# A fused transformer layer on one core: TensorE's transposes of the probabilities, moved behind the other matmuls of the same slot

**Trace summary.** One profiled execution on the slowest core, in us unless ns is written; L12 is line 12 of the kernel. 1 busy time (PEld: TensorE's weight loads), 2 busy tenths in 40 slices (PEclk: granted clock), 3 DMA queues, 4 the chain that ended last, 5 costly groups with the idle time before them and its releaser, 6 DMA issues.

```text
span 3840.4 us, 76848 instructions
## 1 busy us (share of the span) xinstructions
PE 3188.9 (83%) x21879; PEld 2597.5 (68%) x21879; DVE 2560.6 (67%) x5119; ACT 1934.1 (50%) x4782; POOL 1765.6 (46%) x1960
## 2 busy tenths in 40 slices
PE   1588888888889888888888888988888888988865
PEld 1466667776777667777677676777667777767654
DVE  6344556767666777677676676667767667676767
ACT  1355555555555445555555555555555554555431
POOL 3344544445444544544444454444444454445431
PEclk8799999999999999999999989999999999999987
DMA  5333442223333333223322333323332333332320
GB/s 202 80 96 87 110 113 78 73 78 104 96 83 93 82 94 96 80 74 107 101 75 77 91 89 102 93 78 84 97 96 75 82 101 98 83 85 80 89 73 17
DMA packets 226593, 345.15 MB, mean 90 GB/s; under 512 B 56656, under 2 KB 101712, under 8 KB 226384
## 3 DMA queue, kind: packets, MB, share of 16 engines
q1 hardware_dynamic: 226384, 342.60, 32.5%
HBM read 112.73 MB, written 25.17 MB: 36 GB/s over the span
## 4 chain that ended last, share of the span: by engine, by line
PE 47%; DVE 26%; issue 12%; POOL 5%; ACT 4%; SPq 3%; DMA 1%; DVEq 1%; ACTq 1%; POOLq 0%
PE ps L719 9%; PE ps L736 8%; PE ps L616 8%; PE ps L618 7%; PE ps L617 7%; DVE nmax L1018 7%; DVE rot L984 4%; PE ps L703 4%; PE ps L704 4%; POOL arena L1177 2%; DVE fstats L939 2%; ACT arena L877 2%; DVE h L949 2%; DVE qtmp L1055 1%; DVE qtmp L947 1%
## 5 line engine op out<-in xcount | busy, mean ns | idle before, releaser
L1177 POOL TENSOR_SCALAR arena<-arena,rinv 128x128 f32<-128x128 f32 (+7 forms) x1029 | 775.7, 754 | 1764.5 <-DVE rinv L1026 1763.1
L854 ACT ACTIVATE arena<-ps,nmax 128x128 f32<-128x128 f32 (+7 forms) x1029 | 765.7, 744 | 1400.0 <-DVE nmax L1018 1394.8
L1018 DVE TENSOR_REDUCE nmax<-ps 128x1 f32<-128x128 f32 (+7 forms) x1029 | 770.5, 749 | 549.7 <-PE ps L706 542.2
L719 PE MATMUL ps<-identf,arena 128*128 128x128 f32 x4612 | 744.4, 287 | 233.3 <-POOL arena L1177 125.7
L877 ACT COPY arena<-ps 128x512 f32<-128x512 f32 (+3 forms) x1539 | 693.4, 485 | 122.4 <-PE ps L736 91.4
L719 PEld LDWEIGHTS ps<-identf,arena 128*128 128x128 f32 x4612 | 506.7, 144 | 334.9 <-issue 162.5
L703 PE MATMUL ps<-kh,qs 128*128 128x384 f32 (+5 forms) x1541 | 567.9, 370 | 105.5 <-ACT v L830 70.6
L736 PE MATMUL ps<-arena,v 128*64 128x256 f32 (+1 forms) x5120 | 555.6, 363 | 0.0
L704 PE MATMUL ps<-kl,qs 128*128 128x384 f32 (+5 forms) x1541 | 538.6, 351 | 0.0
L736 PEld LDWEIGHTS ps<-arena,v 128*64 128x64 f32 x5120 | 345.2, 137 | 165.6 <-issue 0.5
L1163 POOL TENSOR_TENSOR rot<-rot 128x512 f32<-128x512 f32 x263 | 358.1, 1362 | 111.4 <-DVE rot L984 111.4
(11 more groups left out here) (210 smaller groups left out, 6230.5 us busy)
## 6 DMA issues: line engine op xcount, KB each, us to landing
qs<-rot SPq DMA_DIRECT2D x1040, 64.0 KB, 2.0
kh<-rot SPq DMA_DIRECT2D x1040, 64.0 KB, 2.0
kl<-rot SPq DMA_DIRECT2D x1040, 64.0 KB, 2.0
w_in<-win_split SPq DMA_DIRECT2D x66, 512.0 KB, 3.7
w_v<-wv_split SPq DMA_DIRECT2D x33, 512.0 KB, 3.2
w_out<-wout_split SPq DMA_DIRECT2D x33, 512.0 KB, 3.9
resid<-in_x SPq DMA_DIRECT2D x9, 1024.0 KB, 5.6
mid<-resid SPq DMA_DIRECT2D x32, 256.0 KB, 2.3
```

The lines of the kernel that those rows point to most:

```text
L719: mm = pe.transpose(ps[:, 4 + tg % 2, j * P:(j + 1) * P], prob(u, (j0 + j) * P, P), identf[:, :])
L854: act.activation(prob(u, 0, w).rearrange("p (c k) -> p c k", k=chunk), src, ACT.Exp, bias=nmax[:, u % STATS:u % STATS + 1], scale=1.0, acc ...
L1018: dve.tensor_reduce(nmax[:, u % STATS:u % STATS + 1], ps[:, b0:b0 + w // chunk, 0:chunk], axis=AX.XY, op=ALU.max, negate=True).then_inc(ma ...
L1177: pool.tensor_scalar(pr, pr, rinv[:, u % STATS:u % STATS + 1], 1.0, ALU.mult, ALU.mult).then_inc(prob_ok, 1)
```

**Starting point.**

- time, median of 3 runs: 3843.47 us (3843.28 to 3850.59)
- profiled execution, its time and its span: 3842.21 us, 3840.4 us
- PE busy: 3188.9 us, 83% of the span
- DVE busy: 2560.6 us, 67%
- ACT busy: 1934.1 us, 50%
- POOL busy: 1765.6 us, 46%
- chain that ended last, by engine: PE 47%, DVE 26%, issue 12%, POOL 5%, ACT 4%
- mean granted TensorE clock: 0.936 of full speed

**Reference program.**

```python
x = x + attn(layernorm(x))        # q, k rotated; causal softmax; y @ W_out.T + b_out
x = x + ffn(layernorm(x))

def fp4_linear(x, w):             # blocks of 16 along the last axis, scale = max|x| / 6
    return einsum("bsk,nk->bsn", fp4_quant_dequant(x), fp4_quant_dequant(w))
def ffn(x):
    h = silu(fp4_linear(x, w_gate)) * fp4_linear(x, w_up)     # 256 -> 704
    return fp4_linear(h, w_down)                              # 704 -> 256
```

**Modification.** On PE alone the order of the parts within a slot becomes: scores, product with v, FFN, fill (q, k, v), transposes, output projection. The instructions, their number and their semaphores stay as they were, and so do the streams of the other four engines.

```diff
-            steps(pe, (scores, pv, transposes, ffn, fill, proj))
+            steps(pe, (scores, pv, ffn, fill, transposes, proj))
```

**Predicted.** PE, busy 83% of the span, was taken to set the pace. Of 233 us of transposes' waits about 155 us would be hidden and about 80 us given back, leaving some 75 us gain: 3768 us, 8 in 10 between 3695 and 3838 us.

**Effect.** Change in run time: -0.22%.

The changed kernel takes 3832.59 us (3827.47 to 3838.72, 18 runs) against 3840.26 us of the kernel before (18 runs): ratio 0.9978, 95% interval 0.997 to 0.9985. That is 0.2% faster, by 7.7 us, where 75 us were forecast.

A forecast was written before the change was run, and what follows sets the result against it.

The forecast's parts named there:

- that slots with FFN or projection matmuls have something ready: PE's slots: 26 of 32 have FFN or projection matmuls to fill the transposes' waits; about 155 of 233 us hidden.
- slot 24's gate matmul as ready: PE in slot 24: after waiting 0.51 us for POOL it did FFN matmuls that were ready; now they fill the wait.
- hidden waiting is saved time: PE, which sets the pace: about 155 us of the transposes' waits hidden count as gain, before part is given back.
- The term for what is given back: FFN transposes' waits for DVE's rounding and places where DVE is the limit: together about 80 us of the gain lost.
- DVE's limit: DVE, with 26% of the chain, gets no faster; where it is the limit, PE only arrives earlier and waits longer.
- the FFN's own transposes: Their waits for DVE's rounding, 72.1 and 45.2 us: the probabilities' transposes used to run inside and now come behind.
- ACT, which takes its FFN piece ahead of its copies: ACT's order within a slot: it already takes FFN work before its copies, so PE's new order suits it; no separate size.

**Why the prediction was wrong in size.**

The prediction was that PE's waits for the transposes of the probabilities, 233 us in all, would be hidden for two thirds, that 80 us of that would be given back, and that 75 us would stay, for 3768 us. The kernel got faster by 7.7 us, to 3832.6 us. The direction held and the time lies inside the range (3695 to 3838 us); the gain was too large by a factor of about ten.

- **The main cause.** A slot is the work around one unit of 128 queries, 32 to a step. The times of slots here are times between DVE's maxima of the scores, one per slot, in the two traces. Where the change filled a wait with work that was ready (slots 0, 1 and 29), or let ACT finish sooner (slot 27, which shows in slot 28), it gained 2.2 us a step, some 62 us in the 28 steps with an FFN. It lost 1.3 us a step, 37 us, in slots 8, 10 and 24, where the work put first was itself waiting, and some 15 us in small amounts elsewhere. Shown by runs: with the transposes behind in slots 0, 27 and 29 alone the kernel took 3796.9 us, 44.7 us less than before; with them behind in slots 8, 10 and 24 alone it took 3879.4 us, 37.8 us more; with them behind everywhere but in those three, 3787.4 us, 54.2 us less. The last two add up to 16 us of gain, with some 6 us of uncertainty on each, against 8 us for the full change.
- **The step that failed first: that slots with FFN or projection matmuls have something ready.** The prediction counted 26 of 32 slots by the kernel's tables. More of the wait vanished than it said, 182 us and not 155. But in slots 10, 21, 22 and 24, which held about half of these waits (3.5 of 6.9 us a step), the FFN's matmul needs an output of DVE that is not there yet either when the transposes wait. The prediction took slot 24's gate matmul as ready because it started without a wait behind the transposes; but in one step of the trace before DVE finished its input at 1722.21 us, and PE had waited for POOL up to 1721.74 us and then made the transposes up to 1722.39 us. The wait of the FFN's matmul had stood in the shadow of the other one, and it came out of it: 51 us more on the gate matmul, 48 us on the down projection, 35 us on the FFN's second transpose.
- **The step that hidden waiting is saved time.** In slots 17 to 23 nothing moved: 25.63 us from the maximum of slot 17 to that of slot 24 before, 25.60 us after, though the transposes had waited 2.5 us a step there. In slots 21 and 22, where that waiting lay, the rows read show the pace set by the chain from DVE's maximum over ACT's exponential and copy back to DVE's subtraction and its rounding of the FFN, and PE waits for it under either name: PE's order was changed, and the maxima stayed 4.4 us apart. The Trainium skill (Perfetto Trace Analysis, Optimization Strategies) says that where the matmul engine idles for other engines, those that block the critical path are the ones to work on. This case's trace agrees in these slots as far as it goes, by those 4.4 us; no run here made DVE or ACT faster.
- **The term for what is given back had the wrong place.** The prediction put at 80 us what DVE's limit and the FFN's own transposes, with the probabilities' transposes now behind their waits, would take back. Of the 182 us of waiting that vanished all but 7.7 us were taken back, some 174 us, most of it as the renamed waits above. And it was not the FFN's transposes that cost time. Moving the probabilities' transposes behind those cost nothing that the maxima show (0.10 us in slot 2 and at most 0.01 us in slots 3, 9, 20, 21 and 23, where they stand). The losses were 0.44 us a step each at the gate matmuls in slots 10 and 24 and, in the mean, 0.45 us in slot 8, where every fourth step holds a layernorm that waits for DVE. In these slots it is not the longest wait that costs, but a wait ahead of the transposes after which DVE next waits for PE.
- **What was right.** A wait of the transposes for the softmax chain is really filled where the other matmul is ready (slots 0 and 1 together 1.24 us a step, slot 29 0.43 us), and ACT, which takes its FFN piece ahead of its copies, does run better with PE in the same order: slot 28, which has no other matmul, became 0.55 us shorter by what slot 27 does, also with slot 28 itself left as it was.

The small rest, slots 13 to 16 with +0.32 and +0.43 against -0.34 and -0.35 us, is a shift within four slots and nearly cancels. Slot 4's 0.14 us comes with slots 8, 10 and 24: it was 0.15 us with those three alone turned and 0.01 us with all but those three. How it comes about, and the 0.16 us of slot 5, were not followed to a cause.

**What to carry to other kernels.**

A wait in a profile names the condition that ended last in the order as it is. Before you reorder an in-order engine to fill that wait, ask when the inputs of the work you move ahead are ready: if later, the wait only changes its name, and where the next engine waits for the result, the work moved behind comes on top. Measure what a slot is worth between two marks that both kernels have, slot by slot, and choose the order per slot: the same two orders, chosen slot by slot, gave 54 us here where one order for all gave 8.

**What was not expected.**

Some single slots act on their own, across five engines tied by semaphores. From the maximum of slot 10 the time changed by +0.44 us with all transposes behind, by +0.45 us with only those of slots 8, 10 and 24 behind, and by 0.00 us in both kernels that left slot 10 alone; for slot 24 it was +0.44, +0.44, 0.00 and 0.00 us. For slot 28 it was -0.55 us in the three kernels that turned slot 27 and 0.00 us in the one that did not. It does not hold everywhere. Slot 8 lost 0.45 us with all behind and 0.30 us with the three alone, and behind the maximum of slot 1 the gain was 1.24 us with all behind and 0.70 us with only slots 0, 27 and 29 behind. Over a step the differences sum to -1.54 us with slots 0, 27 and 29 behind, -1.89 us with all but 8, 10 and 24, and +1.20 us with those three alone; times 28 steps with an FFN that is -43, -53 and +34 us, and -44.7, -54.2 and +37.8 us were measured. So the traces account for the measured times; that the slots simply add up is not shown by it.
